# Negative softmax maxima by DMA through DRAM instead of TensorE transposes, with maxima units, projections and splits moved ahead

### What does this kernel compute?

```python
def _attention(x, W_qkv, W_out, b_out):            # x: (2, 1024, 256), 16 heads of 64
    q, k, v = split(x @ W_qkv, 3), per head
    attn = jnp.einsum('bqhd,bkhd->bhqk', q, k) * scale
    attn = jax.nn.softmax(attn, axis=-1)
    out = jnp.einsum('bhqk,bkhd->bqhd', attn, v).reshape(Bq, Tq, INNER)
    return out @ W_out + b_out

mod = jax.nn.silu(c) @ W_mod + b_mod
sh_msa, sc_msa, g_msa, sh_mlp, sc_mlp, g_mlp = jnp.split(mod, 6, axis=-1)
x = x + g_msa * _attention(_modulate(_layernorm(x), sh_msa, sc_msa), W_qkv, W_out, b_out)
x = x + g_mlp * _ff(_modulate(_layernorm(x), sh_mlp, sc_mlp), W1, b1, W2, b2)   # MLP of 1024, exact gelu
# second block: linear attention (softmax of q over the head, of k over the sequence), 16 heads of 16
...
return x + gate_msa * h
```

### Which lines change?

The transposes on TensorE and the copy to `mb` go. VectorE negates the eight maxima of each query row, transposes them in 32x32 blocks into `negT`, SyncE stores four pieces of it to DRAM, waits for them, and loads the result into all 128 partitions of `mb` (one buffer for each chunk) by a broadcast. Every score buffer is filled from `mb` by ScalarE, the first of a chunk too. The max units are moved two of each chunk (one double step) ahead, some of them before the first pair of a batch; the projections of a pair start in the last double steps of two pairs before; the GpSimd splits and bias parts get other steps, and SyncE's weight loads stand between the round trips. The last output product uses two halves of its PSUM banks. Changed start flags of matmuls are left out below with a few declarations.

```diff
@@ -49,13 +49,13 @@
 
 STEP2 = STEPS // 2
 
-BIAS_STEPS = (8, 8, 8, 10)
+BIAS_STEPS = (10, 11, 12, 13)
 STAT_STEPS = (1, 4)
 LEAD_STEP = 6
 VECTOR_ADDS = (6, 7) + tuple(range(TT + 1, STEPS))
 NORM_STEP = 8
-SPLIT_V_STEP = 4
-SPLIT_STEP = 13
+SPLIT_V_STEPS = (4, 2)
+SPLIT_STEPS = (9, 7)
 LN3_BEFORE = 3
 LN1_AFTER = 3
 
@@ -65,12 +65,12 @@
 
-OWN_UNITS = [("max", 1, n) for n in range(3, 8)]
-NEXT_UNITS = [("max", 0, n) for n in range(8)] + [("max", 1, n) for n in range(3)]
+OWN_UNITS = [("max", 1, n) for n in range(5, 8)]
+NEXT_UNITS = [("max", 0, n) for n in range(8)] + [("max", 1, n) for n in range(5)]
 
 PROLOGUE = [("proj", 0), ("proj", 1), ("proj", 3), ("max", 0, 0), ("max", 0, 1), ("proj", 2), ("max", 0, 2), ("v", 0),
             ("max", 0, 3), ("max", 0, 4), ("v", 1), ("max", 0, 5), ("v", 2), ("max", 0, 6), ("max", 0, 7), ("v", 3),
-            ("max", 1, 0), ("max", 1, 1), ("max", 1, 2)]
+            ("max", 1, 0), ("max", 1, 1), ("max", 1, 2), ("max", 1, 3), ("max", 1, 4)]
 
 EARLY_GATES = 6
 COLUMNS_AFTER = [("v", 0), ("max", 0, 3), ("max", 0, 4), ("v", 1), ("max", 0, 5), ("v", 2), ("max", 0, 6), ("max", 0, 7)]
@@ -78,11 +78,11 @@
 
 BESIDE_W1 = {2 * n + 1: ("proj", k) for n, k in enumerate((0, 1, 3, 2))}
-BESIDE_W1[9] = ("v", 0)
-BESIDE_W2 = NEXT_UNITS[:8]
-AFTER_W2 = NEXT_UNITS[8:]
+BESIDE_W1.update({9: ("v", 0), 12: NEXT_UNITS[0], 14: NEXT_UNITS[1]})
+BESIDE_W2 = NEXT_UNITS[2:10]
+AFTER_W2 = NEXT_UNITS[10:]
 LATE_VALUES = [("v", 1), ("v", 2), ("v", 3)]
-NEXT = [BESIDE_W1[n] for n in sorted(BESIDE_W1)] + NEXT_UNITS + LATE_VALUES
+NEXT = [BESIDE_W1[n] for n in sorted(BESIDE_W1)] + BESIDE_W2 + AFTER_W2 + LATE_VALUES
 
 def unit(p, n):
@@ -92,16 +92,18 @@
     return p + 1, NEXT_UNITS[n - len(OWN_UNITS)]
 
-def product_beside(p, d):
-
-
-    if p == PAIRS - 1:
-        return None
-    if d in (0, 1, 3, 4):
-        return p + 1, ("proj", {0: 0, 1: 1, 3: 3, 4: 2}[d])
+def products_beside(p, d):
+
+
+    if p == 0 and d < 3:
+        return [(1, ("proj", k)) for k in ((0, 1), (3,), (2,))[d]]
+    if d < 2 and p < PAIRS - 1:
+        return [(p + 1, ("proj", 3 - d))]
+    if d in (3, 4) and p < PAIRS - 2:
+        return [(p + 2 - p % 2, ("v", 2 * (p % 2) + d - 3))]
     if d in (6, 7) and p < PAIRS - 2:
-        return p + 2 - p % 2, ("v", 2 * (p % 2) + d - 6)
-    return None
+        return [(p + 2, ("proj", d - 6))]
+    return []
 
 def sums_beside(p, d):
...
@@ -272,8 +276,7 @@
         pt[1] = sb("pt1", [P, 4, T], F32R)
         place[0] = k1 + 32768
 
-        mlb = at("mlb", [P, 2 * TPC, P], F32, place[0] + (PAIRS - 2) * 4 * T)
-        mb = at("mb", [P, 2, CH], F32, place[0] + (PAIRS - 1) * 4 * T)
+        mb = at("mb", [P, NC, 2, CH], F32, place[0] + (PAIRS - NC) * 4 * T)
         OTh = sb("OTh", [P, PAIRS, T], F32R)
         qh, ql, kh, kl = ([pt[par][:, n, :] for par in range(2)] for n in range(4))
         assert place[0] <= nc.sbuf_usable_end, place[0]
@@ -316,12 +319,17 @@
         scb = at("scb", [P, B, KD, P], F32, k1 + 16384 + 4096)
 
+        neg_rows = nc.dram_tensor("negative_rows", [2 * TPC, P], F32).ap()
+
         ps = ctx.enter_context(nc.psum_tensor("ps", [P, 8, 512], F32))
         st = [ps[:, 0:2, :], ps[:, 2:4, :]]
         o_ps = ps[:, 4, :]
         ring = [ps[:, n, :] for n in (6, 7, 5, 0, 1)]
 
-        y_ps = [ps[:, n, 0:D] for n in range(4)]
+        def y_ps(j0, t):
+
+            first = D if j0 == 16 and t >= 4 else 0
+            return ps[:, t % 4, first:first + D]
 
         def lnT_ps(b, k, h, j):
 
...
@@ -437,6 +446,24 @@
             assert n == N_CONST_DMAS
             load_w(0, 1)
 
+            def negative_maxima(b, p, c):
+
+
+                m = (b * PAIRS + p) * 2 + c
+                sp.wait_ge(mx_step, 3 * (m + 1))
+                if m > 0:
+                    sp.wait_ge(neg_ld, 16 * m)
+                for i in range(4):
+                    sp.dma_start(neg_rows[:, i * 32:(i + 1) * 32], negT[i * 32:i * 32 + 2 * TPC, :]).then_inc(neg_st, 16)
+                sp.wait_ge(neg_st, 64 * (m + 1))
+                if m > 1:
+                    sp.wait_ge(fill_done, (m - 1) * TT)
+                if p == 0 and b > 0:
+                    sp.wait_ge(y_full, (b - 1) * 24 + 16)
+                sp.dma_start(mb[:, c, :, :].rearrange("p h q -> p (h q)"),
+                             neg_rows.rearrange("n q -> (n q)").partition_broadcast(P)).then_inc(neg_ld, 16)
+
+            negative_maxima(0, 0, 0)
             for b in range(B):
                 def pair(p, par):
                     last = p == PAIRS - 1
@@ -445,15 +472,19 @@
                         sp.wait_ge(mod_done, MOD_OPS)
                         sp.wait_ge(st_full, (b * PAIRS + p) * STEPS + 1 + ST_CREDIT)
                         sp.dma_start(Wof[:, :, :], W_out.rearrange(rows, p=P)).then_inc(wo_ld, 16)
+                    if p == 0:
+                        load_wv(b, 1)
+                    negative_maxima(b, p, 1)
+                    if p < PAIRS - 2:
+                        load_w(b, p + 2)
+                    elif not last and b < B - 1:
+                        load_w(b + 1, 0)
                     if not last:
-                        if p % 2 == 0 and p < PAIRS - 2:
-                            load_wv(b, p // 2 + 1)
-                        elif p % 2 == 0 and b < B - 1:
-                            load_wv(b + 1, 0)
-                        if p < PAIRS - 2:
-                            load_w(b, p + 2)
-                        elif b < B - 1:
-                            load_w(b + 1, 0)
+                        negative_maxima(b, p + 1, 0)
+                    if p % 2 and p < PAIRS - 3:
+                        load_wv(b, (p + 3) // 2)
+                    elif p == PAIRS - 3 and b < B - 1:
+                        load_wv(b + 1, 0)
                     if last and b < B - 1:
 
                         sp.wait_ge(rest_done, 4 * (b + 1) * PAIRS)
...
@@ -616,11 +648,9 @@
                             attention_rest(b, PAIRS - 3)
                         if last and s == 10:
 
-                            pool.wait_ge(neg_full, 2 * g + 2)
+                            pool.wait_ge(fill_done, g * STEPS + TT)
                             attention_lead(b, PAIRS - 2, slice(0, T))
                             attention_rest(b, PAIRS - 2)
-                        if last and s == 12 and b < B - 1:
-                            split_w(b + 1, 0)
                         if last and s == 13:
 
                             pool.wait_ge(fill_done, (b + 1) * PAIRS * STEPS)
@@ -634,14 +664,16 @@
                             for n in range(4):
                                 if BIAS_STEPS[n] == s:
                                     add_bias_part(b, n)
-                        if s == SPLIT_V_STEP and p % 2 == 0:
+                        if s == SPLIT_V_STEPS[p > 0] and p % 2 == 0:
                             if p < PAIRS - 2:
                                 split_wv(b, p // 2 + 1)
                             elif b < B - 1:
                                 split_wv(b + 1, 0)
-                        if s == SPLIT_STEP:
+                        if s == SPLIT_STEPS[p > 0]:
                             if p < PAIRS - 2:
                                 split_w(b, p + 2)
+                            elif not last and b < B - 1:
+                                split_w(b + 1, 0)
                         if last and s in VECTOR_ADDS:
 
                             continue
...
@@ -805,11 +837,12 @@
                     for bank, _, before in uses:
                         dve.wait_ge(ring_free[bank], before + 2)
                     v.tensor_reduce(mx[:, :], mpart[:, :, :], AX.X, ALU.max).then_inc(mx_step, 1)
-                    dve.wait_ge(mx_step, 2 * m + 1)
+                    dve.wait_ge(mx_step, 3 * m + 1)
+                    v.tensor_scalar(neg[:, 0:2 * TPC], mx[:, :], -1.0, None, ALU.mult).then_inc(mx_step, 1)
+                    dve.wait_ge(mx_step, 3 * m + 2)
                     if m > 0:
-                        dve.wait_ge(neg_full, m)
-                    v.tensor_scalar(mlb[:, :, :], mx[:, :].unsqueeze(2).to_broadcast([P, 2 * TPC, P]), -1.0, None,
-                                    ALU.mult).then_inc(mx_step, 1)
+                        dve.wait_ge(neg_st, 64 * m)
+                    v.transpose(negT[:, :], neg[:, :]).then_inc(mx_step, 1)
 
             def beside_item(b, item):
                 if item[0] == "max":
...
@@ -976,9 +1011,8 @@
                             over_sums(b, p - 1, 1, d - 3)
                         if d in (6, 7):
                             over_sums(b, p, 0, d - 6)
-                        wanted = product_beside(p, d)
-                        if wanted:
-                            projection(b, wanted[0], 1 - par, wanted[1], RING[b, p, wanted[1]][0])
+                        for to, item in products_beside(p, d):
+                            projection(b, to, to % 2, item, RING[b, to, item][0])
 
                 for_pairs(pair)
```

(102 more changed lines are left out.)

### What does the profiler show before the change?

The page is one execution under the profiler, slowest core; times in us unless marked ns, Lnnn a source line. Parts: engine busy times, 40 slices in busy tenths (PEclk is TensorE's granted clock), DMA queues, the critical chain, the costliest instruction groups (busy, mean ns, idle before and its releaser), DMA issues. The chain is left out here.

```text
span 1101.0 us, 17765 instructions
## 1 busy us (share of the span) xinstructions
PE 1075.6 (98%) x6844; PEld 707.1 (64%) x6844; DVE 734.5 (67%) x1130; ACT 729.6 (66%) x862; POOL 679.3 (62%) x367
## 2 busy tenths in 40 slices
PE   7999999999999999999999999999999999989997
PEld 6756565656665554888786656565656565559986
DVE  5655656665756569975885656665666666787677
ACT  3277777777777689383256777777777777865534
POOL 2099797979787988101005977987979797920000
PEclk9999999999999999999999999999999999999999
DMA  5001000000000010201002010000000000020101
GB/s 168 20 1 49 10 11 10 1 11 10 11 1 11 10 49 1 87 1 49 1 1 86 11 39 15 6 10 1 20 10 1 11 1 1 1 78 10 39 1 39
DMA packets 23295, 24.62 MB, mean 22 GB/s; under 512 B 1542, under 2 KB 20396, under 8 KB 23212
## 3 DMA queue, kind: packets, MB, share of 16 engines
q1 hardware_dynamic: 23180, 23.48, 6.8%
q10 hardware_dynamic: 32, 0.01, 0.0%
HBM read 21.38 MB, written 2.10 MB: 21 GB/s over the span
## 5 line engine op out<-in xcount | busy, mean ns | idle before, releaser
L801 DVE TENSOR_REDUCE mpart<-ps 128x1 f32<-128x512 f32 x512 | 329.1, 685 | 202.1 <-PE ps L1398 201.5
L657 POOL TENSOR_TENSOR acc<-acc,pb 128x1024 f32<-128x1024 f32 x176 | 431.1, 2450 | 40.1 <-ACT pb L1219 21.0
L1219 ACT ACTIVATE pb<-ps 128x1024 f32<-128x1024 f32 x256 | 258.6, 1023 | 144.0 <-PE ps L1428 142.7
L1449 PE MATMUL ps<-pb,vn 128*64 128x512 f32 x1024 | 247.5, 605 | 0.0
L1180 ACT COPY ps<-mb 128x1024 f32<-128x1024 f32 x222 | 225.8, 1017 | 17.7 <-ACT pb L1219 0.4
L1398 PE MATMUL ps<-pt 64*128 64x512 f32 x1536 | 232.9, 408 | 2.8 <-DVE mpart L801 1.9
L1398 PEld LDWEIGHTS ps<-pt 64*128 64x128 f32 x1536 | 133.9, 184 | 120.8 <-issue 84.4
L1428 PE MATMUL ps<-pt 64*128 64x512 f32 x1536 | 200.9, 391 | 3.0 <-ACT ps L1180 2.5
L1428 PEld LDWEIGHTS ps<-pt 64*128 64x128 f32 x1536 | 143.1, 184 | 46.3 <-ACT ps L1180 9.6
L512 POOL TENSOR_TENSOR rstd<-veps,nhalf 128x4 f32<-128x4 f32 x16 | 17.7, 1106 | 207.2 <-DVE veps L732 207.2
L1449 PEld LDWEIGHTS ps<-pb,vn 128*64 128x64 f32 x1024 | 62.3, 136 | 113.3 <-issue 79.3
(11 more groups left out here) (173 smaller groups left out, 1658.1 us busy)
## 6 DMA issues: line engine op xcount, KB each, us to landing
wraw<-in_L_cond_W_qkv_dram SPq DMA_DIRECT2D x32, 128.0 KB, 2.3
wvraw<-in_L_cond_W_qkv_dram SPq DMA_DIRECT2D x16, 128.0 KB, 2.2
Wof<-in_L_cond_W_out_dram SPq DMA_DIRECT2D x2, 1024.0 KB, 5.4
W1s<-in_L_cond_W_dram SPq DMA_DIRECT2D x2, 1024.0 KB, 5.0
W2s<-in_L_cond_W_dram SPq DMA_DIRECT2D x2, 1024.0 KB, 7.6
xs<-in_x_dram SPq DMA_DIRECT2D x4, 256.0 KB, 5.6
Wm<-in_L_cond_W_mod_dram SPq DMA_DIRECT2D x2, 512.0 KB, 6.4
x_next<-in_x_dram SPq DMA_DIRECT2D x2, 512.0 KB, 4.8
```

The source lines that it names most:

```text
L657: g_.tensor_tensor(acc[:, c, :, :], other, pb[:, s % 4, :, :], ALU.add).then_inc(presum_done, 1)
L801: v.tensor_reduce(mpart[:, h * TPC + t, kc:kc + 1], ring[bank], AX.X, ALU.max).then_inc(ring_free[bank], 1)
L1219: a.activation(pb[:, s % 4, :, :], st[s % 2], ACT.Exp, scale=DH ** -0.5).then_inc(exp_done, 1)
L1449: i = mm(o_ps[h * DH:(h + 1) * DH, :], vn[p // 2 % 2][:, t, p % 2 * P + h * DH:p % 2 * P + (h + 1) * DH], pb[:, s % 4, h, :], start=(t == ...
```

### How fast was the old version?

| | |
|---|---|
| median of 3 runs | 1103.43 us (1102.02 to 1104.37) |
| profiled execution, its own time | 1102.75 us |
| its span in the trace | 1101.0 us |
| TensorE (PE) busy | 1075.6 us (98%) |
| VectorE (DVE) busy | 734.5 us (67%) |
| ScalarE (ACT) busy | 729.6 us (66%) |
| GpSimd (POOL) busy | 679.3 us (62%) |
| transposes of the negative maxima, L1414 | 272, 36.7 us of PE |
| copies of them to `mb`, L1174, and fills of `st`, L1180 | 32 of 1015 ns, 222 of 1017 ns |
| idle before the first of a group of L1414, waiting for ACT pb L1219 | 11.6 us in 32 waits |
| 16 DMA engines busy with queue q1 | 6.8% |

### What was predicted before the run?

The prediction took TensorE to set the time where the change acts. From 1103.4 us it took 28 for the transposes and added 2 for the fills at the batch starts: 1077 us, range 1067 to 1090.

### Faster or slower?

Run time went down by 0.78%.

The changed kernel takes 1094.63 us (1091.95 to 1095.5, 5 runs) against 1103.43 us: 0.9922 of the time before, 95% interval 0.9908 to 0.9935. It is faster by 8.8 us, a third of the 26.4 us forecast, and lies above the range. The profiled execution took 1094.63 us.

A forecast was written before the change was run, and what follows sets the result against it.

The forecast's parts named there:

- TensorE sets the time in the steady pairs: Steady window: TensorE busy all of the 100 us, ScalarE 73.93, GpSimd 83.84; only instructions taken from TensorE shorten the span.
- A group of transposes holds TensorE for 0.82 us: TensorE's stream, first weight load at 327.89 to the next product's at 328.71: one group of eight transposes takes 0.82 us.
- All 34 groups pay: Whole kernel: all 272 transposes, eight to a group, leave TensorE's stream, giving 34 x 0.82 = 28 us.
- The round trip through DRAM takes about 7 us and has about 12: Four small stores, then a 512 KB broadcast: about 7 us, with about 12 us available, so nothing waits.
- The strongest way to a slower kernel, a late trip: Trip with SyncE queueing takes 13.5 us; 32 chunks wait 1.5 us each, 48 us in all, 1125 us; slower: chance 0.08.
- Projections, maxima and splits only move, so TensorE's sum stays: On TensorE: projections, maxima and splits only change place, so its sum for them stays the same.
- ScalarE's fills at the two starts cost 2 us: Start of each of two batches: both score buffers need a ScalarE fill behind the trip, 1 us each, 2 us in all.

### Why was the prediction wrong in size?

The kernel became faster, by 8.8 us and not by 26.4. **Main cause of the missing gain:** the change moved a projection to the last double step (d = 7) of pairs 0 to 5, and there the ring bank that the projection holds is one of the two that the next pair's first max unit needs. TensorE waits for ScalarE's cast and VectorE's subtraction, and in twelve of the thirty steady places where a group of transposes was taken out, it gets back only 0.08 of 0.82 us. With nothing changed but the order of the ring banks, so that the next pair begins with other banks, the time is 1085.45 us instead of 1094.63: these twelve double steps fall from about 7.2 to 6.40 us, 9.5 us together.

- *TensorE sets the time in the steady pairs.* Right. Taking its transposes out shortened the double step d = 3 from 7.26 to 6.46 us in the steady pairs, and to 6.42 with nothing moved, while ScalarE's busy time stayed (729.6 and 731.5 us).
- *A group of transposes holds TensorE for 0.82 us.* Right, where TensorE sets the pace. With the transposes of the thirty steady groups left out of the kernel before, and nothing moved, it took 1080.93 us against 1102.20: 21.3 us, of 30 x 0.82 = 24.6. In its trace the stretches from the first scores to pair 7 of both batches, with 28 of the groups, are 23.5 us shorter, against 28 x 0.82 = 23.0.
- *All 34 groups pay.* Too many. In pair 7, the last of a batch, there are no projections, and TensorE does not set the pace: with its group left out its steps were no shorter (31.71 us against 31.48 in the first batch, 34.00 against 33.02 in the second). Its two groups count for nothing, and part of what pair 6 gains is given back there. The four groups at the starts gave way to fills by ScalarE. The timeline of the changed kernel at the end of pair 6 and in pair 7 shows GpSimd's six additions, back to back, then its normalisation, and ScalarE's copy and TensorE's products behind it:

```profile
394.04 15.05 POOL L689 TENSOR_TENSOR acc<-acc,pb 128x1024 f32<-128x1024 f32 x6
...
409.05 1.28 POOL L604 TENSOR_TENSOR OT<-o_raw,rec 128x512 f32<-128x512 f32 x1
...
410.42 0.59 ACT L1228 COPY o_raw<-ps 128x512 f32<-128x512 f32 x1 [1.69 <-POOL OT L604]
...
411.15 1.08 PE L1467 MATMUL ps<-pb,vn 128*64 128x512 f32 x4 [1.13 <-ACT o_raw L1228]
```

  ScalarE waits 1.69 us for GpSimd, and TensorE 1.13 us for ScalarE. That GpSimd and ScalarE pace pair 7 is read from this trace; no run changed their work. The Trainium skill (Perfetto Trace Analysis, "Optimization Strategy") says that the most-contended engine can change over a kernel. The trace agrees: in the steady stretch of the kernel before TensorE is busy all of the time, in pair 7 of the changed kernel it is busy for 29.89 of 34.4 us, as long as ScalarE with 29.96.
- *The round trip through DRAM takes about 7 us and has about 12.* Right: 6.0 us, with 5.5 to spare before the first fill. With the broadcast load made twice, 4.2 us longer, the steady pairs kept their 50.7 us. The kernel took 9.5 us more; its trace shows 1.3 us of that ahead of the first scores and 7.0 in pair 7 of the first batch, where the load of the next batch's `x` stands behind the trip. The strongest way to a slower kernel, a late trip, did not happen.
- *Projections, maxima and splits only move, so TensorE's sum stays.* **This is the step that failed:** it put what the moves cost at nothing. The sum of TensorE's work stays (272 matmuls fewer, the transposes), but a projection at the end of a pair brings a chain of two other engines in front of the next unit of the ring, 1.59 us of wait where the better bank order leaves 0.81. In the kernel before, a value product stood there, in pairs 1 to 5 in the same bank; ScalarE's copy alone sets it free, and that ended 0.6 us before TensorE wanted the bank. I read the wait of the double step from the kernel before and did not go through the bank order of the new one.
- *ScalarE's fills at the two starts cost 2 us.* Not borne out: something near 2 us shows only at the first start of the profiled execution, and by luck. There the first scores start at 52.41 us instead of 51.92, and the first double step takes 7.83 us against 6.44 in the trace of the kernel with only the bank order changed. The clock fell in the first trace and not in the second (last section), and in the second the first scores start at 51.53, earlier than before the change. From the last double step of pair 7 to the first scores of the second batch are 146.83 us against 147.52. The transposes that went there and the max units that came are in these times too.

The sum of what is missing: 26.4 us forecast; 21.3 for the thirty steady groups alone; 16.75 with the moves and the better bank order (1102.20 - 1085.45); 8.8 as it stands. The last is against the 1103.43 us that the kernel before took beside it; against 1102.20 it would be 7.6, so the step between the last two is uncertain by about 1 us. Of the 4.5 us between the second and the third, 2 lie in the two projections that went from pair 6 to pair 0: with the better bank order a pair 0 costs 3.3 us more than with the transposes alone out, and a pair 6 only 2.4 less, in each batch. The other 2.5 us aren't settled: the two traces differ by 1.8 us in all, and the runs of the kernel with the better bank order spread over 4 us (1082.35 to 1086.49).

### What carries over to other kernels?

Work that is only moved still takes a buffer with it: before counting a removal as gain, walk the order of a small ring of buffers through the new schedule and ask who frees the buffer that the next unit of the bottleneck engine takes, and by what chain. A ring that starts anew at each outer step can put the last user of one step and the first of the next on the same buffer; letting the order run on cost nothing that showed here and gave 9 us. And count a removed instruction only in the stretches in which its engine sets the pace: a last stage with less work for it gives no share.

### What did the hardware show?

**A small VectorE operation waited for GpSimd.** The negation of 128 x 8 elements has this spread (duration in ns, min/median/max), and the longest lies beside a GpSimd operation:

```profile
L841 DVE TENSOR_SCALAR neg<-mx x32: 170/421/2287, 43.4 to 939.3; 128x8 f32<-128x8 f32 x32
```

```profile
389.20 2.37 POOL L576 TENSOR_TENSOR Wol<-Wof,Woh 128x1024 fp32r<-128x1024 f32 x1
389.31 2.29 DVE L841 TENSOR_SCALAR neg<-mx 128x8 f32<-128x8 f32 x1
```

It begins 0.11 us behind GpSimd's and ends 0.03 us after it, thirteen times as long as the shortest. It is no single case: 21 of the 32 begin while a GpSimd operation has over 0.1 us to run, and all of them end 0.03 us after that one; the other 11 take 0.17 us each. The Trainium skill (SBUF — State Buffer, "Who interferes with whom") says that a `tensor_scalar` can enter a mode in which it needs the ports that VectorE shares with GpSimd, and that the later of the two then blocks for the whole instruction. The trace agrees with the blocking; in which mode the negation ran it doesn't show. It delayed no fill here, since the trip had room.

**The clock fell behind short gaps at the start.** Windows of the changed kernel (length in us, then busy us of PE, PEld, DVE, ACT and POOL, then the granted clock, the share of the DMA engines and GB/s):

```profile
10.00:12.00 2.00, 1.17 (x11) 1.09 (x11) 2.00 (x5) 0.00 (x0) 1.27 (x1) 1.00 1.06 371
12.00:14.00 2.00, 2.00 (x10) 1.91 (x9) 1.93 (x14) 1.02 (x2) 0.00 (x0) 0.52 1.06 374
...
50.00:52.00 2.00, 0.97 (x6) 0.55 (x6) 2.00 (x5) 0.65 (x1) 0.00 (x0) 1.00 0.09 30
52.00:54.00 2.00, 1.58 (x10) 1.03 (x12) 0.46 (x1) 1.70 (x3) 0.00 (x0) 0.76 0.00 0
54.00:56.00 2.00, 2.00 (x12) 1.29 (x8) 0.00 (x0) 1.91 (x3) 0.00 (x0) 0.50 0.00 0
56.00:58.00 2.00, 2.00 (x9) 1.51 (x8) 1.29 (x2) 0.69 (x1) 1.17 (x1) 0.89 0.00 0
```

Around 50 us TensorE waits for VectorE's maxima and then for the first fill: it is busy for 0.97 of the 2 us before 52, and then works at a granted clock of 0.50, the lower level of 1.2 GHz, at 54 to 56 us although it is busy throughout. At 12 us the clock had fallen too, behind 2 us in which TensorE was busy for 1.17. The trace of the kernel with only the bank order changed has a gap at the second place (0.75 of 2 us busy) and no fall; its first double step is the one of 6.44 us. At 10 to 12 us it was busy throughout, and the clock stayed at 1.00 there as well. Why the second gap brought a fall in one trace and not in the other is open.
